# Expert slots of 256 rows in place of 512, with the combination written out

**Profile.** How to read it: one execution, slowest core, us unless ns; L and a number is a source line. 1 busy time by engine, 2 the same in 40 slices (tenths; PEclk the granted TensorE clock), 3 DMA queues, 4 the chain that set the end, 5 groups by cost and what they waited for, 6 DMA issues and landing times. The chain is left out here.

```text
span 3454.9 us, 58221 instructions
## 1 busy us (share of the span) xinstructions
PE 2932.5 (85%) x18910; PEld 2540.3 (74%) x18926; DVE 2497.9 (72%) x6692; ACT 1513.0 (44%) x4364; POOL 923.5 (27%) x1149
## 2 busy tenths in 40 slices
PE   3776999999999999999958898889885899999920
PEld 3776888888888888888846777777774687878810
DVE  9986777777787887777756877787774736565635
ACT  5533444444444444444435565665564423333302
POOL 0002333333333333333312222222221252122145
PEclk9999999999999999999978999999996999999965
DMA  2212000000000000000010000000004414555545
GB/s 81 86 58 70 9 14 18 18 18 18 18 18 18 18 18 15 18 18 18 16 53 7 25 26 13 26 26 25 14 20 177 133 51 157 202 194 188 183 129 187
DMA packets 129827, 207.60 MB, mean 60 GB/s; under 512 B 75122, under 2 KB 77811, under 8 KB 123539
## 3 DMA queue, kind: packets, MB, share of 16 engines
q1 hardware_dynamic: 115090, 164.74, 14.3%
q0 software_dynamic: 14592, 41.04, 4.4%
HBM read 139.61 MB, written 66.14 MB: 60 GB/s over the span
## 5 line engine op out<-in xcount | busy, mean ns | idle before, releaser
L835 POOL TENSOR_TENSOR turn<-turn 128x256 f32<-128x256 f32 x272 | 200.5, 737 | 795.6 <-DVE turn L900 795.6
L430 PE MATMUL proj<-xTh,wqh 128*128 128x256 f32 x1024 | 298.0, 291 | 0.0
L432 PE MATMUL proj<-xTh,wql 128*128 128x256 f32 x1024 | 289.3, 282 | 0.0
L431 PE MATMUL proj<-xTl,wqh 128*128 128x256 f32 x1024 | 289.2, 282 | 0.0
L430 PE MATMUL acc<-woh,oTh 128*128 128x512 f32 x512 | 226.3, 442 | 41.7 <-DVE oTl L980 37.5
L990 DVE TENSOR_SCALAR prob<-prob,inv 128x128 f32<-128x128 f32 (+1 forms) x512 | 254.1, 536 | 9.1
L971 DVE CUSTOM_DVE_ANT_0 prob<-sc,mask 128x128 f32<-128x128 f32 (+1 forms) x512 | 162.1, 354 | 121.7 <-PE sc L432 120.4
L797 ACT ACTIVATE oTh<-oTp 128x256 fp32r<-128x256 f32 x256 | 98.0, 383 | 346.5 <-PE oTp L432 346.5
L1421 ACT ACTIVATE b_prob<-b_prob,b_mx 128x128 f32<-128x128 f32 (+1 forms) x512 | 227.2, 447 | 33.5 <-DVE b_mx L1599 32.1
L802 ACT ACTIVATE prob<-prob,mx 128x128 f32<-128x128 f32 (+1 forms) x512 | 227.0, 446 | 27.7 <-DVE mx L971 27.7
L840 POOL TENSOR_TENSOR ql<-turn,qh 128x256 fp32r<-128x256 f32 x240 | 176.8, 737 | 133.7 <-ACT qh L773 133.7
(11 more groups left out here) (375 smaller groups left out, 9725.0 us busy)
## 6 DMA issues: line engine op xcount, KB each, us to landing
e_wraw<-in_wexp SPq DMA_DIRECT2D x24, 1536.0 KB
ys<-e_yb SPq DMA_DIRECT2D x23, 1024.0 KB, 4.4
h<-kout SPq DMA_DIRECT2D x16, 512.0 KB, 3.9
xs<-h SPq DMA_DIRECT2D x32, 256.0 KB, 3.0
res<-h SPq DMA_DIRECT2D x32, 256.0 KB, 3.8
h<-res SPq DMA_DIRECT2D x16, 512.0 KB, 2.8
b_x<-h SPq DMA_DIRECT2D x16, 512.0 KB, 4.1
h<-b_y SPq DMA_DIRECT2D x16, 512.0 KB, 3.1
```

Of the source, the lines that this page charges most:

```text
L430: pe.matmul(out, lhs[0], rhs[0], start=start, stop=False)
L431: pe.matmul(out, lhs[0], rhs[1], start=False, stop=False)
L432: return pe.matmul(out, lhs[1], rhs[0], start=False, stop=stop)
L835: pool.tensor_tensor(a, a, b, ALU.add).then_inc(rope_sum, 1)
```

**Starting point.**

| What | Value |
|---|---|
| Median of 3 runs | 3456.7 us (3455.62 to 3457.05) |
| The profiled execution, and its span | 3456.71 us, 3454.9 us |
| PE, DVE, ACT, POOL busy over the span | 85%, 72%, 44%, 27% |
| 3000 to 3050 us (slots): PE, DVE, ACT, POOL busy of 50 us | 48.79, 29.69, 19.27, 12.11 |
| the same: granted clock, DMA share, GB/s | 1.00, 0.55, 189 |
| Six issues of the slot's weight load, first and last | 2959.4 and 3053.7 us |
| 3350 to 3400 us (combination): DVE, ACT, POOL busy | 25.60, 8.78, 34.81 |
| the same: DMA share, GB/s | 0.64, 198 |

**Reference program.**

```python
logits = ht @ router_w
probs = jax.nn.softmax(logits, axis=-1)
topv, topi = jax.lax.top_k(probs, K)                      # E, F, K = 8, 256, 2
topv = topv / jnp.sum(topv, axis=-1, keepdims=True)
w_dense = jnp.zeros((t, e), ht.dtype).at[jnp.arange(t)[:, None], topi].set(topv)
g = jnp.einsum('td,edf->tef', ht, w_gate)
u = jnp.einsum('td,edf->tef', ht, w_up)
eo = jnp.einsum('tef,efd->ted', jax.nn.silu(g) * u, w_down)
moe = jnp.einsum('te,ted->td', w_dense, eo)
sh = jax.nn.silu(ht @ sw_gate) * (ht @ sw_up) @ sw_down
return (moe + sh).reshape(b, s, d)
...
h = _layernorm(h + _L1_ffn_ref(h, ...), axis=-1)
```

**Modification.** A slot has 256 rows (`RS = 2` tiles of 128), and there are 39 slots. Every slot still loads and splits its expert's full weights. The weight load is cut in three, each with its own semaphore, and a third of the raw buffer is loaded again as soon as it has been split. The copy of a slot's down result out of PSUM moves from VectorE to ScalarE. The combination's loop of three iterations is written out, and its gathers read their indices in place, not from a copy.

```diff
-SLOTS = (TOPK * T + E * (CHUNK - 1)) // CHUNK
+RS = 2
+SLOT = RS * P
+SLOTS = (TOPK * T + E * (SLOT - 1)) // SLOT
...
         def load_w(j, s):
-            sp.wait_ge(w_lo, j * 3)
             e = sp.value_load(owner[0:1, bass.ds(s, 1)], min_val=0, max_val=E - 1)
-            sp.dma_start(wraw[:, :], w_in[bass.ds(e, 1)].rearrange("o p n -> (o p) n")).then_inc(raw_landed, 16)
+            for part, (a, b) in enumerate(W_PARTS):
+                sp.wait_ge(w_lo, j * 3 + (part - 2))
+                sp.dma_start(wraw[:, a:b], w_in[bass.ds(e, 1)].rearrange("o p n -> (o p) n")[:, a:b])\
+                  .then_inc(raw_landed[part], 16)
...
             for c in range(CD):
-                mm = mm3(pe, gu[2 * f + k][:, :], [part(y, c, f) for y in w], [y[:, c, :] for y in x], c == 0,
-                         c == CD - 1)
+                mm = mm3(pe, gu[2 * f + k][:, 0:it.cols], [part(y, c, f) for y in w],
+                         [y[:, c, 0:it.cols] for y in x], c == 0, c == CD - 1)
...
         def weights(it):
-            act.wait_ge(raw_landed, it.j * 16 + 16)
             if it.slot:
-                act.wait_ge(d_ready, it.n * 4 - 4)
-            for a, b in W_PARTS:
+                act.wait_ge(d_ready, tiles_before(it.n - 1))
+            for part, (a, b) in enumerate(W_PARTS):
+                act.wait_ge(raw_landed[part], it.j * 16 + 16)
                 act.activation(wb[it.wbuf][0][:, a:b], wraw[:, a:b], ACT.Copy).then_inc(w_hi, 1)
...
+        def down(it):
+            if not it.slot:
+                return
+            if isinstance(it.n, int) and it.n == SHARED:
+                act.wait_ge(d_used, SHARED * ROWS + 2)
+            act.wait_ge(y_stored, it.n * 16 - 16 * SHARED)
+            for t in range(RS):
+                act.wait_ge(d_ready, it.tiles + (t + 1))
+                act.activation(yb[:, t, :], dn[t % 2][:, :], ACT.Copy).then_inc(d_used, 1)
...
     def groups(eng, body):
 
-        with eng.Fori(0, TT // NB - 1) as i:
-            body(i, 0, True)
-            body(i, 1, True)
-        body(TT // NB - 1, 0, False)
-        body(TT // NB - 1, 1, False)
+        for i in range(TT // NB):
+            for half in range(2):
+                body(i, half, i < TT // NB - 1)
...
         def gather(t, b):
-            pool.tensor_copy(pl[b][:, :], place[:, :, bass.ds(t, 1)].rearrange("p k o -> p (k o)")).then_inc(copied, 1)
-            pool.wait_ge(copied, t + 2)
-            carry_wait(pool, pool_passed)
             for k in range(2):
-                pool.indirect_dma_start(g[b][k][:, :], None, rows, bass.IndirectOffsetOnAxis(pl[b][:, k:k + 1], 0))\
+                pool.indirect_dma_start(g[b][k][:, :], None, rows, bass.IndirectOffsetOnAxis(place[:, k, t:t + 1], 0))\
                     .then_inc(landed[b // GROUP], 16)
```

More of the change, by code:

```diff
@@ L1646 @@
 SHARED = T // CHUNK
-SLOTS = (TOPK * T + E * (CHUNK - 1)) // CHUNK
+RS = 2
+SLOT = RS * P
+SLOTS = (TOPK * T + E * (SLOT - 1)) // SLOT
 ITEMS = SHARED + SLOTS
-NL = SLOTS * ROWS
+NL = SLOTS * RS
 WCOLS = 2 * CD * F + CF * D
@@ L1680, in __init__, with tiles_before @@
         self.wbuf = (parity + 1) % 2 if slot else 0
+        self.rows = RS if slot else ROWS
+        self.cols = self.rows * P
+        self.tiles = tiles_before(n)
+def tiles_before(n):
+    if isinstance(n, int) and n <= SHARED:
+        return n * ROWS
+    return n * RS + SHARED * (ROWS - RS)
 class Chunk:
@@ L1756, in item_segments, with half_of @@
     call("down", Item(ITEMS - 1, True, (ITEMS - 1) % 2))
+def half_of(it, part):
+    return range(part * (it.rows // 2), (part + 1) * (it.rows // 2))
 def expert_items(nc, m, res, place, share, w_in, rms_in, router_in, tri_in, small_in, tok_in, ident_in, h3,
@@ L1794, in expert_items @@
     idx = m.sb("e_idx", [P, NL], U32)
-    idx4 = m.sb("e_idx4", [P, ROWS], U32)
+    idx4 = m.sb("e_idx4", [P, RS], U32)
     tp = [m.ps(f"e_tp{n}", [P, D]) for n in range(2)]
@@ L1843, in expert_items @@
     y_stored = m.sem("e_y_stored")
-    raw_landed = m.sem("e_raw_landed")
+    raw_landed = [m.sem(f"e_raw_landed{k}") for k in range(3)]
     w_hi = m.sem("e_w_hi")
@@ L1873, in _ @@
             if k == 1:
-                sp.dma_start(wraw[:, :], w_in[E]).then_inc(raw_landed, 16)
+                for part, (a, b) in enumerate(W_PARTS):
+                    sp.dma_start(wraw[:, a:b], w_in[E][:, a:b]).then_inc(raw_landed[part], 16)
         def store_xn(ch):
@@ L1894, in load_w @@
         def load_w(j, s):
-            sp.wait_ge(w_lo, j * 3)
             e = sp.value_load(owner[0:1, bass.ds(s, 1)], min_val=0, max_val=E - 1)
-            sp.dma_start(wraw[:, :], w_in[bass.ds(e, 1)].rearrange("o p n -> (o p) n")).then_inc(raw_landed, 16)
+            for part, (a, b) in enumerate(W_PARTS):
+                sp.wait_ge(w_lo, j * 3 + (part - 2))
+                sp.dma_start(wraw[:, a:b], w_in[bass.ds(e, 1)].rearrange("o p n -> (o p) n")[:, a:b])\
+                  .then_inc(raw_landed[part], 16)
         def after_down(it):
             if it.slot:
-                sp.wait_ge(d_used, it.n * 4 + 6)
+                sp.wait_ge(d_used, it.tiles + (RS + 2))
                 s = it.n - SHARED
-                sp.dma_start(ys[bass.ds(s, 1)].rearrange("o p r d -> (o p) r d"), yb[:, :, :]).then_inc(y_stored, 16)
+                sp.dma_start(ys[bass.ds(s, 1)].rearrange("o p r d -> (o p) r d"), yb[:, 0:RS, :]).then_inc(y_stored, 16)
         def after_weights(it):
@@ L1912, in after_inputs @@
                 return
-            sp.wait_ge(t_ready, it.n * 4 + 4)
+            sp.wait_ge(t_ready, it.tiles + ROWS)
             load_x(it.n + 1)
@@ L1965, in inputs @@
             if it.slot:
-                pe.wait_ge(g_landed, it.n * (16 * ROWS) - (SHARED - 1) * (16 * ROWS))
+                pe.wait_ge(g_landed, it.n * (16 * RS) - (SHARED - 1) * (16 * RS))
             else:
                 pe.wait_ge(x_loaded, it.n * 16 + 16)
-            for t in range(2 * part, 2 * part + 2):
-                pe.wait_ge(x_lo, it.n * 4 + (t + 1))
+            for t in half_of(it, part):
+                pe.wait_ge(x_lo, it.tiles + (t + 1))
                 for c in range(CD):
@@ L1976, in gate_up @@
             if f == 0 and k == 0:
-                pe.wait_ge(x_lo, it.n * 4 + 6)
+                pe.wait_ge(x_lo, it.tiles + (it.rows + 2))
                 pe.wait_ge(w_lo, it.j * 3 + 2)
@@ L1992, in down @@
             a, w = aT[it.parity], wb[it.wbuf]
-            for t in range(ROWS):
-                pe.wait_ge(d_used, it.n * 4 + (t + 1))
+            for t in range(it.rows):
+                pe.wait_ge(d_used, it.tiles + (t + 1))
                 for f in range(CF):
@@ L2044, in inputs @@
         def inputs(it, part):
-            for t in range(2 * part, 2 * part + 2):
-                act.wait_ge(t_ready, it.n * 4 + (t + 1))
+            for t in half_of(it, part):
+                act.wait_ge(t_ready, it.tiles + (t + 1))
                 if t == 0 and not (isinstance(it.n, int) and it.n < 1):
@@ L2056, in gate_up @@
                     act.wait_ge(a_lo, it.n * 2 + (f - 1))
-                act.activation(sg[f][:, :], gu[2 * f][:, :], ACT.Silu).then_inc(silu_done, 1)
+                act.activation(sg[f][:, 0:it.cols], gu[2 * f][:, 0:it.cols], ACT.Silu).then_inc(silu_done, 1)
                 return
@@ L2060, in gate_up @@
             if f == 0 and not (isinstance(it.n, int) and it.n < 1):
-                act.wait_ge(d_ready, it.n * 4 - 4)
-            act.activation(aT[it.parity][0][:, f, :], sg[f][:, :], ACT.Copy).then_inc(a_hi, 1)
-        item_segments(act, {"route_masks": route_masks, "inputs": inputs, "gu": gate_up, "weights": weights})
+                act.wait_ge(d_ready, tiles_before(it.n - 1))
+            act.activation(aT[it.parity][0][:, f, 0:it.cols], sg[f][:, 0:it.cols], ACT.Copy).then_inc(a_hi, 1)
+        def down(it):
[7 more added lines that the diff above has]
+                act.activation(yb[:, t, :], dn[t % 2][:, :], ACT.Copy).then_inc(d_used, 1)
+        item_segments(act, {"route_masks": route_masks, "inputs": inputs, "gu": gate_up, "down": down,
+                            "weights": weights})
     @block.gpsimd
@@ L2099, in gather @@
             s = n - SHARED
-            pool.tensor_copy(idx4[:, :], idx[:, bass.ds(s * ROWS, ROWS)]).then_inc(idx_copied, 1)
+            pool.tensor_copy(idx4[:, :], idx[:, bass.ds(s * RS, RS)]).then_inc(idx_copied, 1)
             pool.wait_ge(idx_copied, s + 1)
             carry_wait(pool, pool_passed)
-            for r in range(ROWS):
+            for r in range(RS):
                 pool.indirect_dma_start(xin[:, r, :], None, xn, bass.IndirectOffsetOnAxis(idx4[:, r:r + 1], 0))\
@@ L2110, in after_inputs @@
                 return
-            pool.wait_ge(t_ready, it.n * 4 + 4)
+            pool.wait_ge(t_ready, it.tiles + it.rows)
             gather(it.n + 1)
@@ L2201, in route_sums @@
             c(dve.tensor_tensor(cum[:, :, :], cum[:, :, :], tot[:, :, :], ALU.subtract))
```

(48 more changed lines are left out.)

**Outcome.** The kernel now needs 1.4% less time.

The changed kernel takes 3408.24 us, the median of 3 runs (3407.26 to 3413.15), against 3456.7 us (3455.62 to 3457.05). The ratio of its runs to those of before is 0.9864, with a 95% interval of 0.9842 to 0.9887: 1.1 to 1.6% faster. The profiled execution took 3408.24 us, with a span of 3406.4 us.

The account below looks back on a forecast made before the run. TensorE, held up by the weight-splitting chain, was taken to bound the slots and GpSimd the combination: -5 (slots) - 21 (copies) - 3 (loop) - 3 (last slot) = -32, cut to -29 us, so 3428 us, 8 in 10 between 3396 and 3462.

Parts of the forecast that it names:

- 21 us from the copies: Combination: GpSimd's gathers no longer wait for index copies, only the usual 0.3 us before an issue; 21 us saved.
- 3 us from the loop: Combination: loop addressing goes when the loop is written out; 3 us saved.
- 60 us of matmuls go: Slots: 9.6 us of TensorE work each, 374 us for 39, against about 434 us for 23 before.
- a chain of weight splitting: Slots: down's end to next gate matmul takes 4.2 us against 2.9 us of matmuls; only 5 of 60 us left.
- the 9.6 us that the columns alone were said to take: New slot on TensorE: 48 short matmuls 5.8 us, 12 long ones 2.8 us, 8 transposes 1.0 us.
- 39 slots at 11.0 us leave 5 us: Slots: a period of 6.7 + 4.3 = 11.0 us, 39 take 429 us against about 434 us before.
- the last slot's shorter down and store give 3 us: End of the slots: the last slot's shorter down and store save about 3 us.
- 3 us are taken off for register waits: Whole sum: the saving of 32 us is cut to 29 us for longer waits of registers.
- The rival: Slots: a late third or longer ScalarE queue makes the period 12.3 us, kernel 3475 us; slower given 0.13.
- 0.55 us for it: Slots: ScalarE empties the last down tile before its weight copies, 0.55 us of the 4.2 us chain.

**Why the prediction was right, and which of its sizes were off.**

Main cause: the change made the kernel 43.4 us faster, 26.9 us of it in the combination, where GpSimd no longer copies row indices ahead of its gathers, and 16.5 us in the slots. With the copies put back alone, the combination took 141.3 us again, against 115.4 us. The forecast was 29 us less than before, 3428 us, within 3396 to 3462 us; the measured 3408.24 us lies in that range, 20 us under the forecast.

- **The combination: GpSimd paces it, 21 us from the copies and 3 us from the loop.** The mechanism was right, the sizes were not. The trace of before had 10.5 us of copies and 25.4 us of waits behind them; less 0.3 us of ordinary issue for each of 32 copies that makes 26.3 us, and the prediction put 21 us on it. The copies alone measured 25.9 us, and the loop only 1.0 to 1.4 us: with copies and no loop, the waits behind the copies were 26.0 us, about as before.
- **The slots: 60 us of matmuls go, and a chain of weight splitting takes nearly all of it back.** The mechanism was right. The prediction put 4.2 us between the end of down and the next gate matmul: ScalarE empties the last tile, copies two thirds, and VectorE subtracts. The trace shows 4.27 us, from 3008.52 us, when TensorE goes on behind the last down matmul, to 3012.79 us. The period was forecast as 11.0 us and measured 10.87 us. With the gate and up thirds split ahead of down, TensorE's wait fell from 42.0 to 3.3 us and the period to 9.76 us, close to the 9.6 us that the columns alone were said to take.
- **39 slots at 11.0 us leave 5 us, the last slot's shorter down and store give 3 us, and 3 us are taken off for register waits.** These terms were mis-sized most: 5 us net were counted (5 + 3 - 3) and 16.5 us gained.
  - The prediction's terms of the chain add up to 4.2 us, but its period holds 4.3 us. With 4.2 us the period is 10.9 us, 39 of them take 425 us, and 9 us are left of 434 us. With the measured 10.87 us it is 10 us.
  - About 2 us more are waits that the first slots did not have: 46.3 us ahead of the gate matmuls in all, where 39 times 1.24 us would be 48.4 us.
  - The last slot gave 4.3 us and not 3 us. From its last gate or up matmul to the first gather of the combination it was 16.2 us before and 9.2 us after, and 2.8 us of that are 12 down matmuls fewer, which the periods already count.
  - The 3 us for registers have no row behind them. TensorE's gap is 1.24 us in the loop and 1.20 us in the three slots behind it, where the program is written out, so no more than about 1 us is to be seen.
- **The rival: a third of the weights lands late, and the period is 12.3 us.** It did not happen: ScalarE's weight copies wait for no load. But the margin is small. With one load of 1.5 MB per slot, ScalarE waited 28 times for it, the period rose to 11.33 us and the slots took 563.3 us, as long as before the change. So without the thirds the smaller slots gain nothing.
- **The place of the down copy.** Moving this copy from VectorE to ScalarE put it on the chain, where the prediction counted 0.55 us for it. With the copy back on VectorE the chain was 0.40 us shorter, the slots 14.6 us, and the kernel took 3394.08 us.

The total of 48.5 us in median holds 5.1 us in the profile that are not the slots' or the combination's: the layers ahead of them end 5.0 us earlier, and in kernels with the same code there this end lies anywhere from 2626.8 to 2633.2 us. That, the 5 us missing on the copies, and the slots' 11 us make up the distance from the forecast 29 us, less about 2 us for the loop that was overcounted.

The Trainium skill, "DMA: Bandwidth & Descriptors", section "Anatomy of one DMA — SWDGE (gpsimd) path", fits a transfer issued by GpSimd with about 2.0 us plus its bytes over 436 GB/s. For a load of 1.5 MB that is an estimate of 5.6 us, and of 3.2 us for a third. Here, issued by SyncE amid other transfers, they measured 6.4 and 4.9 us from issue to landing: longer than by the fit, and as in the fit far from three to one.

**What to carry to other kernels.**

When a tile is made smaller, list the work that does not shrink with it, here the split of an expert's weights, and find where in the segment it starts: no engine lacked the time for the split (from 3000 to 3100 us VectorE and ScalarE were each busy 61% of the time), it only started too late, and the same work placed ahead of the down copies gave 33 us more. A buffer that is freed piece by piece should be waited for piece by piece, both by the load that fills it and by the engine that reads it. And a small copy on GpSimd costs more than its own time where the next instruction waits for it: here a copy of two columns took 0.32 us in mean, and without the 32 of them the combination was 0.81 us shorter for each.

**What the runs showed of the hardware that was not expected.**

- A load of 1.5 MB landed in 6.4 us in median, a third of it, 0.5 MB, in 4.9 us when three follow each other. A third is only 1.5 us faster than the whole, so its size is not all of the gain: the first third is also issued 2.3 us ahead of the last, which goes out when the single load would.
- GpSimd's power on 128 x 4 elements took 1040 ns in mean with the index copies in the combination and 1273 ns without them, with the gathers closer together; part of what the gathers gained went there (8.3 us before, 10.2 us after). With the copies put back it took 1042 ns. What slows it was not tried.
- The last slot's down matmuls began, before the change, after TensorE had been idle for 2.24 us. From the third to the tenth they started 0.43 us apart, and the granted clock from 3299 to 3303 us was 0.57; further on they were 0.23 us apart, at 1.00. After the change the idle time there was 1.49 us, and from 3283 to 3286.6 us the clock was 1.00. This is about 1.6 us of the last slot's 4.3 us. The first of these matmuls before the change:

```profile
3299.03 0.50 PE L430 MATMUL e_dn<-e_wh,e_aTh 128*128 128x512 f32 x1 [2.24 <-DVE e_aTl L2256]
...
3299.71 0.63 PE L432 MATMUL e_dn<-e_wh,e_aTl 128*128 128x512 f32 x1
3300.14 0.63 PE L430 MATMUL e_dn<-e_wh,e_aTh 128*128 128x512 f32 x1
```

- The layers ahead of the experts, identical in all seven kernels that were measured, ended up to 6.4 us apart (2626.8 to 2633.2 us) from profile to profile. A change of 0.2% of the whole is not to be read from two spans without such marks.
